# Delta memory: where a group's sixteen value projections stand among its key products and its mixing

## The chip, the cores and the metric

The kernel runs as one program on 1 core of a Trainium2 chip. The metric is the device time of one execution in microseconds (us); a version's time is the median of its runs. In the profile PE is TensorE's matmul side and PEld its weight loads, DVE is VectorE, ACT is ScalarE, POOL is GpSimd, SP is SyncE.

## The reference

The kernel computes a layer chain on x (8 x 512 tokens of 128 channels): linear attention, a top-2 expert layer, a delta memory, and a second expert layer, each with a residual sum. The change lies in the delta memory alone. Cut to what matters:

```python
def _L0_attn_b_ref(h, w_qkvb, w_o, ln_g, ln_b):          # h: layer-normed x, 8 steps x 512 sequences x 128
    qkvb = (h @ w_qkvb.T).reshape(slen, bsz, N_HEAD, 3 * D_HEAD + 1)      # 16 heads of 64
    q, k, v, beta = jnp.split(qkvb, [D_HEAD, 2 * D_HEAD, 3 * D_HEAD], axis=-1)
    q = jax.nn.elu(q) + 1.0                               # then divided by its sum; k likewise
    ...
    def step(W, xs):                                      # over the 8 steps
        v_old = jnp.einsum('bhij,bhj->bhi', W, kt)
        W = W + (bt * (vt - v_old))[..., :, None] * kt[..., None, :]
        return (W, jnp.einsum('bhij,bhj->bhi', W, qt))
    ...
    attn_out = layer_out @ w_o.T
    return _layer_norm(h + attn_out, ln_g, ln_b)
```

As only eight steps stand in a row, the kernel solves the recurrence in closed form: the output at a step is a mix of the values of that and the earlier steps, with coefficients that come from products of keys with keys and queries.

## The kernel before

The 512 sequences are cut into four groups (`NG`) of 128, each of 1024 tokens (128 sequences x 8 steps). Group g goes through these stages:

- **turn(g)**: TensorE transposes the normed tokens `h` (written by DVE's `normalize(g)`) into two PSUM banks of a ring of four (`ring`), and ACT copies them to `hT`.
- **keys_and_queries(g)**: for eight pairs of heads p, `project(p)` makes four 128x512 projections (L1692) into the ring; ACT takes their exponential (L1840), DVE combines it with the bank into `kq` (L2061, semaphore `kq_ready`), and a bank is free again when DVE has read it. `products(p)` then makes eight matmuls of key and query sums (L1699, into `b_s`) and 64 small matmuls of keys with keys and queries (L1713, into the two `g_bank`s), which ACT copies to `wide` (`gram_copy(p)`, L1831 and L1833). The next pair's L1713 waits until these copies are done. `project(p + 1)` is issued ahead of `products(p)`, so the last two products, of pairs 6 and 7, follow each other directly.
- the products go by DMA through DRAM to `coef`; DVE solves for the coefficients (`solve`, in 15 parts, most of them placed between the steps of the next group's keys), and they come back by DMA as `mix_tok`, which DVE and ACT spread into blocks (`early`; L2006 on DVE, L1854 on ACT).
- **values(g)**: sixteen 128x512 projections (L1659) of eight token chunks x two channel halves into the ring, each copied by ACT to `v` (L1811, semaphore `v_ready`). The next group's turn stands between the eighth and the ninth. Of a chunk, one half follows the other.
- **mix_values(g)**: for each pair of heads, 32 matmuls of `v` with the spread coefficients (L1752) into two ring banks, two copies by ACT (L1866, `outT`), and eight output projections (L1737).

The program order on TensorE and ACT is written out by hand: keys(0); then for m = 0 to 3: values(m), keys(m + 1), mix(m). DVE's order is written out too: between two groups' keys it holds the next group's normalization, sums of expert parts (`add_parts`, L2125), the residual and its layer norm (L105), and steps of the second expert layer's router; then come the combinations L2061 of the next keys. Inside an engine nothing overtakes. A 128x512 float32 matmul is two weight loads and two matmul records in the trace, a wait beyond an instruction's first is an instruction of its own.

## Time and profile before

| | before |
|---|---|
| time, median of 3 runs (us) | 1149.71 (1148.26 to 1153.91) |
| profiled execution: its own time (us) | 1147.46 |
| its span (us) | 1145.7 |
| PE busy in the span | 87% |
| DVE, ACT, POOL busy | 48%, 47%, 31% |
| mean granted clock of TensorE | 0.935 |

The span runs from the first to the last instruction, 1.76 us less than that execution's own time. The delta memory takes the stretch from about 490 to 920 us; the four keys stages lie at 495 to 551, 567 to 623, 666 to 718 and 776 to 826 us. In rows of the timeline a group of equal instructions is one row: start, length, engine, line, operation, what is written and read, count, and in brackets the idle time of the engine ahead of it and what ended it. "issue" is idle time in which the engine waited for nothing that the profile shows.

### The profile page before, as it was taken

How to read it: one execution, taken by the hardware profiler on the slowest of the kernel's cores; microseconds unless marked ns; L12 is line 12 of the kernel's file. 1: busy time of each engine (PE TensorE's matmuls, PEld its weight loads, DVE VectorE, ACT ScalarE, POOL GpSimd, SP SyncE). 2: the span in 40 equal slices, each digit the busy share in tenths (PEclk: the TensorE clock that was granted, in tenths of full speed). 3: DMA queues.
4: the chain of work that ended last, by engine and by line, in shares of the span. 5: the costliest groups of instructions: out<-in, count | busy, mean ns of one | idle time of the engine just before them, and what ended most of it. 6: DMA issues, size and time to landing. Idle time of an engine off the chain costs nothing.

```text
span 1145.7 us, 31835 instructions
## 1 busy us (share of the span) xinstructions
PE 991.2 (87%) x12175; PEld 731.9 (64%) x12175; DVE 552.4 (48%) x1906; ACT 544.0 (47%) x1082; POOL 359.2 (31%) x361
## 2 busy tenths in 40 slices
PE   7999999999896899789888999889989887656991
PEld 6465566665795799644445744754576777556991
DVE  5145544545543222155596577458767564130103
ACT  3534333333042455456656666736655444224770
POOL 2101223312155565410202010232141254554551
PEclk9999999999897899899999999989999898677996
DMA  8543344223131221230202201301081111112316
GB/s 220 168 90 64 89 95 94 54 59 85 31 85 48 82 75 50 65 99 3 75 3 54 62 1 40 79 19 43 19 236 46 51 49 40 52 48 70 86 37 222
DMA packets 79732, 82.78 MB, mean 72 GB/s; under 512 B 12143, under 2 KB 60100, under 8 KB 79072
## 3 DMA queue, kind: packets, MB, share of 16 engines
q1 hardware_dynamic: 65088, 58.29, 19.4%
q0 software_dynamic: 10176, 19.04, 5.9%
q10 hardware_dynamic: 4320, 3.41, 1.1%
q8 instruction: 101, 1.65, 0.6%
q14 instruction: 47, 0.39, 0.1%
HBM read 53.96 MB, written 27.64 MB: 71 GB/s over the span
## 4 chain that ended last, share of the span: by engine, by line
PE 41%; issue 5%; ACT 4%; DVE 3%; another core or an unknown queue 3%; DMA 1%; POOL 1%; SPq 0%; POOLq 0%; ACTq 0%; DVEq 0%
PE b_ring L1692 9%; PE b_ring L1267 6%; PE b_ring L1278 5%; PE b_ring L1659 5%; PE b_g L1713 4%; PE b_g L1737 4%; PE b_ring L1752 3%; PE b_s L1699 3%; ACT early L1854 2%; DMA early<-expert_parts 1%; ACT b_outT L1866 1%; DVE b_kq L2061 1%; PE b_r L241 0%; PE b_r L235 0%
## 5 line engine op out<-in xcount | busy, mean ns | idle before, releaser
L1692 PE MATMUL b_ring<-b_hT,b_qkT 128*128 128x512 f32 x256 | 120.4, 613 | 4.7 <-DVE b_kq L2061 3.4
L2061 DVE SCALAR_TENSOR_TENSOR b_kq<-b_exp,b_ring 128x512 f32<-128x512 f32 x128 | 83.4, 683 | 52.2 <-ACT b_exp L1840 50.9
L1267 PE MATMUL b_ring<-b_v,b_kq 128*128 128x128 f32 x568 | 82.0, 291 | 24.2 <-issue 16.7
L1278 PE MATMUL b_ring<-wide,b_v 128*128 x568 | 81.7, 290 | 21.0 <-ACT b_v L1293 15.8
L1267 PEld LDWEIGHTS b_ring<-b_v,b_kq 128*128 128x128 f32 x568 | 75.1, 206 | 26.3 <-issue 18.3
L271 POOL DMA_INDIRECT expert_rows<-f_route_sent,f_route_place_id x64 | 62.2, 971 | 94.8 <-DVE f_route_place_id L227 50.8
L1267 PE MATMUL a_ring<-phik 128*128 128x128 f32 x568 | 78.6, 283 | 13.6 <-ACT phik L1288 12.1
L1278 PEld LDWEIGHTS b_ring<-wide,b_v 128*128 128x128 f32 x568 | 74.6, 205 | 22.6 <-issue 22.4
L1840 ACT ACTIVATE b_exp<-b_ring 128x512 f32<-128x512 f32 x128 | 72.9, 602 | 30.2 <-PE b_ring L1692 20.0
L1692 PEld LDWEIGHTS b_ring<-b_hT,b_qkT 128*128 128x128 f32 x256 | 46.4, 192 | 59.4 <-issue 45.0
L1278 PE MATMUL a_wide<-wide,phiqT 128*128 x568 | 78.5, 283 | 5.7 <-ACT phiqT L1293 5.7
L1267 PEld LDWEIGHTS a_ring<-phik 128*128 128x128 f32 x568 | 72.1, 199 | 14.9 <-ACT phik L1288 12.7
L1244 POOL DMA_INDIRECT expert_parts<-phiqT,a_rn_wide x59 | 62.7, 1062 | 59.8 <-ACT phiqT L1308 36.3
L971 ACT ACTIVATE phik<-a_ring 128x512 f32<-128x512 f32 x64 | 38.2, 597 | 81.4 <-PE a_ring L816 79.0
L271 POOL DMA_INDIRECT expert_rows<-g_route_sent,g_route_place_id x48 | 52.7, 1097 | 75.6 <-DVE g_route_place_id L227 63.2
L1278 PEld LDWEIGHTS a_wide<-wide,phiqT 128*128 128x128 f32 x568 | 71.8, 198 | 6.7 <-issue 6.5
L1737 PE MATMUL b_g<-b_oT,b_outT 128*128 128x128 f32 x512 | 70.3, 296 | 3.2 <-ACT b_outT L1866 3.1
L1244 POOL DMA_INDIRECT expert_parts<-b_v,b_hT x56 | 57.9, 1035 | 39.7 <-issue 28.9
L1302 DVE COPY phik<-wide 128x512 f32 x71 | 30.3, 430 | 83.2 <-PE a_ring L1267 74.7
L1737 PEld LDWEIGHTS b_g<-b_oT,b_outT 128*128 128x128 f32 x512 | 64.7, 206 | 6.2 <-ACT b_outT L1866 3.7
L1293 ACT ACTIVATE b_v<-b_ring 128x512 f32<-128x512 f32 x71 | 42.6, 601 | 47.3 <-PE b_ring L1267 27.1
L1752 PE MATMUL b_ring<-early,b_v 64*64 64x64 f32 x2048 | 47.2, 226 | 20.2 <-issue 19.3
(327 smaller groups left out, 1904.5 us busy)
## 6 DMA issues: line engine op xcount, KB each, us to landing
a_rn_wide<-norm_compact SPq DMA_DIRECT2D x28, 512.0 KB, 9.9
wide<-in_L_ffn_W SPq DMA_DIRECT2D x32, 256.0 KB, 5.8
a_rn_wide<-expert_rows SPq DMA_DIRECT2D x71, 65.0 KB
b_coef<-gram_compact SPq DMA_DIRECT2D x4, 1024.0 KB, 4.8
early<-expert_parts SPq DMA_DIRECT2D x16, 256.0 KB, 4.9
b_hT<-expert_rows SPq DMA_DIRECT2D x56, 65.0 KB
x<-in_L_attn_a_x SPq DMA_DIRECT2D x8, 256.0 KB, 4.2
early<-expert_parts SPq DMA_DIRECT2D x4, 512.0 KB, 6.0
```

The costliest lines, as they stand in the source:

```text
L271: pool.indirect_dma_start(self.rows, bass.IndirectOffsetOnAxis(self.place_id[:, k, n:n + 1], 0), self.sent[:, n, k, :], None).then_inc(sel ...
L1244: pool.indirect_dma_start(self.parts, bass.IndirectOffsetOnAxis(self.blk[u][:, DIM + 1:ROW].bitcast(U32), 0), self.y[u], None, bounds_chec ...
L1267: ins = pe.matmul(self.hid_bank[j % 2][:, f * P:(f + 1) * P], self.w1_now[:, b % W1_SLOTS, f * P:(f + 1) * P], self.blkT[:, b % HID_SLOTS, ...
L1278: ins = pe.matmul(self.y_bank[j % 2][:, 0:P], self.hidT[:, b % HID_SLOTS, f, :], self.C["w2"][:, bass.ds(e, 1), f, :].rearrange("p a c -> ...
L1293: act.activation(self.hidT[:, b % HID_SLOTS, :, :], self.hid_bank[j % 2][:, :].rearrange("p (f n) -> p f n", f=FC), ACT.Relu).then_inc(sel ...
L1659: pe.matmul(value_bank(k)[:, :], hT[:, m % 2, (k // 2) * P:(k // 2 + 1) * P], C["b_vT"][:, (k % 2) * 512:(k % 2) * 512 + 512], start=True, ...
L1692: pe.matmul(ring[n % 4][:, :], w, hT[:, g % 2, half * 512:half * 512 + 512], start=True, stop=True)\
L1713: ins = pe.matmul(g_bank[hh][32 * j:32 * j + 32, a * 64:(a + 1) * 64], kq[r, p % 2, 0, c:c + 32], kq[r, p % 2, :, c:c + 32], start=True, s ...
L1737: ins = pe.matmul(g_bank[t // 4][:, (t % 4) * P:(t % 4 + 1) * P], outT[:, p % 2, t, :, :], C["b_oT"][:, p, :], start=(p == 0 and t % 4 == ...
L1752: ins = pe.matmul(ring[(2 * p + j) % 4][hh * DH:(hh + 1) * DH, :] .rearrange("c (t a b) -> c t a b", t=T, a=NTAU)[:, :, a, :], v[r, a, hd: ...
L1840: act.activation(exps[:, n % EXPS, :], ring[n % 4][:, :], ACT.Exp, bias=-1.0).then_inc(S["exp_ready"], 1)
L2061: dve.scalar_tensor_tensor(out=kq[:, p % 2, k // 2, (k % 2) * 512:(k % 2) * 512 + 512], in0=exps[:, n % EXPS, :], scalar=1.0, in1=ring[n % ...
```

## The change

Of a group's sixteen value projections, nine now stand where all sixteen stood (for group 0: five), four between the products of pairs 6 and 7 of the next group's keys (for group 0, the first four stand between those products of its own keys), and three behind the products of pair 7, ahead of the mixing. Group 3 has no keys behind it and keeps all sixteen in one piece. The turn of the next group stands behind the sixth value projection instead of the eighth. The order of the sixteen is new: first the eight chunks of channels 0 to 511, then the eight of channels 512 to 1023. The waits follow the new use of the ring; the mixing's first two pairs each wait for the copies that free their banks.

```diff
+        def value_bank(m, k):
+            return ring[k % 4 if k < EARLY or m == NG - 1 else (k - EARLY) % 4 if k < BESIDE_LAST else k - BESIDE_LAST + 1]
+        def values_beside(g):
+            return (0, 0, 4) if g == 0 else (g - 1, EARLY, BESIDE_LAST)
+        def values_ahead(m):
+            return 0 if m else 4, EARLY if m + 1 < NG else 16
...
+            def values(m, first, end):
+                more = m + 1 < NG
+                for k in range(first, end):
+                    if k == TURN_AT and more:
+                        pe.wait_ge(S["v_ready"], 16 * m + TURN_AT)
                         turn(m + 1)
...
-                    pe.matmul(value_bank(k)[:, :], hT[:, m % 2, (k // 2) * P:(k // 2 + 1) * P],
-                              C["b_vT"][:, (k % 2) * 512:(k % 2) * 512 + 512], start=True, stop=True)\
+                    pe.matmul(value_bank(m, k)[:, :], hT[:, m % 2, (k % 8) * P:(k % 8 + 1) * P],
+                              C["b_vT"][:, (k // 8) * 512:(k // 8) * 512 + 512], start=True, stop=True)\
...
                 if g > 0:
-                    pe.wait_ge(S["v_ready"], 16 * g)
+                    pe.wait_ge(S["v_ready"], 16 * (g - 1) + EARLY)
...
                     products(p)
+                    if p == PAIRS - 2:
+                        values(*values_beside(g))
...
             for m in range(NG):
-                values(m)
+                values(m, *values_ahead(m))
                 if m + 1 < NG:
                     keys_and_queries(m + 1)
+                    values(m, BESIDE_LAST, 16)
                 mix_values(m)
```

`EARLY`, `BESIDE_LAST` and `TURN_AT` are 9, 13 and 6. ACT's order follows: four value copies ahead of `gram_copy(7)`, three behind it and ahead of `b_beta` and `outT`. On DVE, POOL and SP nothing moves.

TensorE from the products of pair 6 in keys(1) to the first mixing matmuls of group 0, before:

```order
L1713 MATMUL b_g<-b_kq 32x64 [waits b_kq_ready,b_gram_read0,b_gram_read1]
L1713 MATMUL b_g<-b_kq 32x64 x63
L1699 MATMUL b_s<-b_kq,head_ind 32x256 [waits b_kq_ready]
L1699 MATMUL b_s<-b_kq,head_ind 32x256 x7
L1713 MATMUL b_g<-b_kq 32x64 [waits b_kq_ready,b_gram_read0,b_gram_read1]
L1713 MATMUL b_g<-b_kq 32x64 x63
L1752 MATMUL b_ring<-early,b_v 64x8x8 [waits b_spread_built,b_v_ready,b_kq_ready]
L1752 MATMUL b_ring<-early,b_v 64x8x8 x63
```

The same place now (L1674 are the value projections, L1714 and L1728 the two kinds of products, L1770 the mixing):

```order
L1728 MATMUL b_g<-b_kq 32x64 [waits b_kq_ready,b_gram_read0,b_gram_read1]
L1728 MATMUL b_g<-b_kq 32x64 x63
L1674 MATMUL b_ring<-b_vT,b_hT 128x512 [waits b_kq_ready] x4
L1714 MATMUL b_s<-b_kq,head_ind 32x256 [waits b_kq_ready]
L1714 MATMUL b_s<-b_kq,head_ind 32x256 x7
L1728 MATMUL b_g<-b_kq 32x64 [waits b_kq_ready,b_gram_read0,b_gram_read1]
L1728 MATMUL b_g<-b_kq 32x64 x63
L1674 MATMUL b_ring<-b_vT,b_hT 128x512 [waits b_v_ready] x3
L1770 MATMUL b_ring<-early,b_v 64x8x8 [waits b_v_ready,b_spread_built,b_kq_ready]
L1770 MATMUL b_ring<-early,b_v 64x8x8 x31
L1770 MATMUL b_ring<-early,b_v 64x8x8 [waits b_v_ready]
```

Four value projections have come between the two products, three between the last product and the mixing, and the mixing's second pair has a wait of its own.

ACT at the same place, from the last exponentials of keys(1) to the first spreading of group 0, before:

```order
L1840 ACTIVATE b_exp<-b_ring 128x512 [waits b_kq_ready,b_kq_full] x4
L1831 COPY wide<-b_g 128x8x2x32 [waits b_gram_done]
L1833 COPY wide<-b_g 128x8x2x32
L1831 COPY wide<-b_g 128x8x2x32 [waits b_gram_done]
L1833 COPY wide<-b_g 128x8x2x32
L1845 ACTIVATE b_beta<-b_sums 128x128 [waits b_beta_logit]
L1866 COPY b_outT<-b_ring 128x8x64 [waits b_mixed_full] x4
L1854 ACTIVATE early<-b_mix_tok,b_own 128x256 [waits b_mixed_full,b_tok_loaded]
```

And now (L1830 are the value copies, L1850 and L1852 the copies of the products, L1888 `outT`, L1876 the spreading):

```order
L1859 ACTIVATE b_exp<-b_ring 128x512 [waits b_kq_ready,b_kq_full] x4
L1850 COPY wide<-b_g 128x8x2x32 [waits b_gram_done]
L1852 COPY wide<-b_g 128x8x2x32
L1830 COPY b_v<-b_ring 128x512 [waits b_v_full] x4
L1850 COPY wide<-b_g 128x8x2x32 [waits b_gram_done]
L1852 COPY wide<-b_g 128x8x2x32
L1830 COPY b_v<-b_ring 128x512 [waits b_v_full] x3
L1867 ACTIVATE b_beta<-b_sums 128x128 [waits b_beta_logit]
L1888 COPY b_outT<-b_ring 128x8x64 [waits b_mixed_full] x4
L1876 ACTIVATE early<-b_mix_tok,b_own 128x256 [waits b_mixed_full,b_tok_loaded]
```

Three value copies now stand between the last copies of the products and the `outT` copies that lead to the spreading.

TensorE between the mixing of group 0 and the keys of group 2, before:

```order
L1659 MATMUL b_ring<-b_vT,b_hT 128x512 [waits b_outT_ready]
L1659 MATMUL b_ring<-b_vT,b_hT 128x512 x3
L1659 MATMUL b_ring<-b_vT,b_hT 128x512 [waits b_v_ready] x4
L1640 MATMUL b_ring<-ident,b_h 128x2x8x8 [waits b_h_ready,b_v_ready]
...
L1659 MATMUL b_ring<-b_vT,b_hT 128x512 [waits b_v_ready] x2
L1659 MATMUL b_ring<-b_vT,b_hT 128x512 [waits b_hT_ready] x2
L1659 MATMUL b_ring<-b_vT,b_hT 128x512 [waits b_v_ready] x4
L1682 MATMUL b_s<-b_hT,b_betaT 32x256 [waits b_sums_read,b_v_ready,b_hT_ready]
```

And now (L1651 are the turn's transposes, L1697 the first matmuls of the keys stage):

```order
L1674 MATMUL b_ring<-b_vT,b_hT 128x512 [waits b_outT_ready]
L1674 MATMUL b_ring<-b_vT,b_hT 128x512 x3
L1674 MATMUL b_ring<-b_vT,b_hT 128x512 [waits b_v_ready] x2
L1651 MATMUL b_ring<-ident,b_h 128x2x8x8 [waits b_h_ready,b_v_ready]
...
L1674 MATMUL b_ring<-b_vT,b_hT 128x512 [waits b_v_ready] x2
L1674 MATMUL b_ring<-b_vT,b_hT 128x512 [waits b_hT_ready]
L1697 MATMUL b_s<-b_hT,b_betaT 32x256 [waits b_sums_read,b_v_ready,b_hT_ready]
```

Seven projections have gone from this place, two from ahead of the turn and five from behind it.

## Rows read from the trace of the kernel before

**Rows 1.** The page: busy time; a DMA queue's packets, MB, share of 16 engines

```profile
PE 991.2 (87%) x12175; PEld 731.9 (64%) x12175; DVE 552.4 (48%) x1906; ACT 544.0 (47%) x1082; POOL 359.2 (31%) x361
...
q8 instruction: 101, 1.65, 0.6%
```

**Rows 2.** Timeline, DVE: the first combination of keys(1), keys(2) and keys(3)

```profile
569.24 0.69 DVE L2061 SCALAR_TENSOR_TENSOR b_kq<-b_exp,b_ring 128x512 f32<-128x512 f32 x1 [4.55 <-ACT b_exp L1840]
...
668.50 0.69 DVE L2061 SCALAR_TENSOR_TENSOR b_kq<-b_exp,b_ring 128x512 f32<-128x512 f32 x1 [3.13 <-ACT b_exp L1840]
...
778.17 0.69 DVE L2061 SCALAR_TENSOR_TENSOR b_kq<-b_exp,b_ring 128x512 f32<-128x512 f32 x1 [0.72 <-ACT b_exp L1840]
```

**Rows 3.** Timeline, TensorE: the eighth projection of keys(1)

```profile
575.80 1.12 PE L1692 MATMUL b_ring<-b_hT,b_qkT 128*128 128x512 f32 x2 [2.15 <-DVE b_kq L2061]
```

**Rows 4.** The chain of waits (start, length): group 3's values; groups: ACT's value copies

```profile
865.99 13.83 PE b_ring L1659 x32
...
L1811 ACT COPY b_v<-b_ring 128x512 f32<-128x512 f32 x64 | 37.2, 592 | 28.4 <-PE b_ring L1659 27.9 <-issue 0.3
```

**Rows 5.** Timeline, TensorE: end of keys(1), start of the mixing of group 0

```profile
617.09 1.06 PE L1699 MATMUL b_s<-b_kq,head_ind 128*32 128x256 f32 x12
618.70 0.63 PE L1699 MATMUL b_s<-b_kq,head_ind 128*32 128x256 f32 x4 [0.55 <-issue]
619.25 1.43 PE L1713 MATMUL b_g<-b_kq 64*32 64x64 f32 x123
622.96 0.31 PE L1713 MATMUL b_g<-b_kq 64*32 64x64 f32 x5 [2.27 <-issue]
623.19 2.07 PE L1752 MATMUL b_ring<-early,b_v 64*64 64x64 f32 x123
626.51 0.34 PE L1752 MATMUL b_ring<-early,b_v 64*64 64x64 f32 x5 [1.24 <-issue]
```

**Rows 6.** Timeline, ACT: the same stretch

```profile
623.31 1.07 ACT L1831 COPY wide<-b_g 128x512 f32<-128x512 f32 x1 [4.19 <-PE b_g L1713]
...
625.07 0.33 ACT L1845 ACTIVATE b_beta<-b_sums 128x128 f32<-128x128 f32 x1
...
626.81 1.07 ACT L1866 COPY b_outT<-b_ring 128x512 f32<-128x512 f32 x2 [0.45 <-PE b_ring L1752]
627.77 5.16 ACT L1854 ACTIVATE early<-b_mix_tok,b_own 128x256 f32<-128x256 f32 x8
```

**Rows 7.** Timeline, TensorE and ACT: end of keys(2), then of keys(3)

```profile
714.40 1.07 PE L1699 MATMUL b_s<-b_kq,head_ind 128*32 128x256 f32 x16
...
720.18 1.16 PE L1752 MATMUL b_ring<-early,b_v 64*64 64x64 f32 x64 [1.82 <-issue]
724.08 0.33 PE L1752 MATMUL b_ring<-early,b_v 64*64 64x64 f32 x5 [1.08 <-issue]
...
725.29 5.16 ACT L1854 ACTIVATE early<-b_mix_tok,b_own 128x256 f32<-128x256 f32 x8
...
822.56 1.07 PE L1699 MATMUL b_s<-b_kq,head_ind 128*32 128x256 f32 x16
...
831.55 5.16 ACT L1854 ACTIVATE early<-b_mix_tok,b_own 128x256 f32<-128x256 f32 x8
```

**Rows 8.** Timeline, TensorE: the end of keys(0), and gaps inside keys(0) and keys(2)

```profile
545.42 0.63 PE L1699 MATMUL b_s<-b_kq,head_ind 128*32 128x256 f32 x5
547.06 1.05 PE L1699 MATMUL b_s<-b_kq,head_ind 128*32 128x256 f32 x11 [1.01 <-issue]
...
550.95 0.33 PE L1713 MATMUL b_g<-b_kq 64*32 64x64 f32 x12 [1.52 <-issue]
...
514.49 2.84 PE L1692 MATMUL b_ring<-b_hT,b_qkT 128*128 128x512 f32 x6 [0.95 <-issue]
...
520.90 0.42 PE L1713 MATMUL b_g<-b_kq 64*32 64x64 f32 x23 [1.35 <-issue]
...
689.96 0.33 PE L1713 MATMUL b_g<-b_kq 64*32 64x64 f32 x11 [1.31 <-issue]
```

More of the change, by code:

```diff
@@ L1464, in res_of @@
             return late_res if m == 2 else res
[L1466 to L1467 removed]
+        EARLY, BESIDE_LAST, TURN_AT = 9, 13, 6
+        def value_bank(m, k):
[4 more added lines that the diff above has]
+            return 0 if m else 4, EARLY if m + 1 < NG else 16
         block = ctx.enter_context(nc.Block())
@@ L1642, in turn @@
                     ins.then_inc(S["hT_full"], 1)
[L1644 to L1657 removed]
+            def values(m, first, end):
[3 more added lines that the diff above has]
+                        pe.wait_ge(S["v_ready"], 16 * m + TURN_AT)
+                        turn(m + 1)
+                    if k < 4:
+                        if m == 0:
+                            pe.wait_ge(S["kq_ready"], 29 + k)
+                        elif k == 0:
+                            pe.wait_ge(S["outT_ready"], 16 * m)
+                    elif more and k == EARLY - 1:
+                        pe.wait_ge(S["hT_ready"], 2 * (m + 1) + 1)
+                    elif more and EARLY <= k < BESIDE_LAST:
+                        pe.wait_ge(S["kq_ready"], 32 * (m + 1) + 29 + k - EARLY)
+                    elif more and k >= BESIDE_LAST:
+                        pe.wait_ge(S["v_ready"], 16 * m + k - 2)
+                    else:
                         pe.wait_ge(S["v_ready"], 16 * m + k - 3)
[L1659 to L1660 removed]
+                    pe.matmul(value_bank(m, k)[:, :], hT[:, m % 2, (k % 8) * P:(k % 8 + 1) * P],
+                              C["b_vT"][:, (k // 8) * 512:(k // 8) * 512 + 512], start=True, stop=True)\
                         .then_inc(S["v_full"], 1)
@@ L1663, in values @@
                         routing(routes_of_mixing(1)[1], 2)
-                if m == NG - 1:
+                if not more:
                     routing(routes_of_mixing(2)[1], 2)
@@ L1802, in turned, with values @@
                              ring[q][0:DIM - 1, :].rearrange("c (t b) -> c t b", t=4)).then_inc(S["hT_ready"], 1)
-            def values(m):
-                if m == 0:
+            def values(m, first, end):
+                if m == first == 0:
                     act.wait_ge(S["parts_added"], 6)
-                for k in range(16):
-                    if k == 8 and m + 1 < NG:
+                for k in range(first, end):
+                    if k == TURN_AT and m + 1 < NG:
                         turned(m + 1)
                     act.wait_ge(S["v_full"], 16 * m + k + 1)
-                    act.copy(v[:, k // 2, (k % 2) * 512:(k % 2) * 512 + 512], value_bank(k)[:, :]).then_inc(S["v_ready"], 1)
+                    act.copy(v[:, k % 8, (k // 8) * 512:(k // 8) * 512 + 512], value_bank(m, k)[:, :]).then_inc(S["v_ready"], 1)
                     if m == 2 and k == 3:
@@ L1842, in keys_and_queries @@
                         gram_copy(n // 4 - 1)
+                values(*values_beside(g))
                 gram_copy(PAIRS - 1)
+                if g > 0:
+                    values(g - 1, BESIDE_LAST, 16)
                 act.wait_ge(S["beta_logit"], g + 1)
@@ L1888, in _ @@
             for m in range(NG):
-                values(m)
+                values(m, *values_ahead(m))
                 if m + 1 < NG:
```

18 lines of the change are left out of this document (2 added, 16 removed).

## The prediction

> **What bounds the kernel now.** I read the page first: TensorE is busy for 87% of the span, twice as long as any other engine [rows 1], and the chain of waits names it most often. So the timelines of TensorE's idle stretches in the delta memory came next. They are of three kinds, and the change touches all of them.
>
> The first kind is hardly seen yet. Between two groups' keys DVE has a long list of its own; then it waits for the first exponential: 4.55 us ahead of keys(1), 3.13 ahead of keys(2), 0.72 ahead of keys(3) [rows 2]. These are DVE's reserves. As soon as they are used up, TensorE waits for DVE, since its ring has four banks and DVE empties them; it does so already at the eighth projection of keys(1), for 2.15 us [rows 3].
>
> The second kind is where the products of pairs 6 and 7 and the mixing follow each other (I call it the joint). There TensorE waits for ACT's copies of the products and, more, for nothing that the trace shows: 0.55, 2.27 and 1.24 us in joint 1 [rows 5], 1.01 and 1.52 in joint 0 [rows 8], 1.82 and 1.08 in joint 2 [rows 7].
>
> The third kind is the same gap inside the key loops: 0.95 and 1.35 us in keys(0), 1.31 in keys(2) [rows 8], none in the other two.
>
> These gaps come at a fixed count. In rows 5 the records between one gap and the next are 4 + 123 = 127, then 5 + 123 = 128, each with a weight load, so with the waits 256 instructions. The instruction queue brought 101 packets of 1.65 MB / 101 = 16 KB, and 24,350 matmuls and loads make 241 to a packet [rows 1]. So I read the gaps as ends of blocks of 256 instructions where the next block hasn't come. From one late block to the next took 622.96 - 618.70 = 4.26 us, 626.51 - 622.96 = 3.55 [rows 5], 550.95 - 547.06 = 3.89 [rows 8], 724.08 - 720.18 = 3.90 [rows 7]. I take 3.9: TensorE can't run 256 instructions in less. The products of one pair are 288 and need 1.00 + 1.41 us by their starts and ends, so two of them in a row run into it.
>
> The Trainium skill (Runtime: NRT & Kernel Launch, section "Instruction fetch mechanics") says that the stream is refilled in blocks of 256 instructions while the current one runs, and that the cost of crossing a block's end is mostly hidden. The block's size agrees with the 127 and 128 records above; that the cost is hidden does not hold in the joints. By that rule nothing but waits would be left in the sums below, which is the first rival.
>
> **The change, part by part.** Sixteen values take 13.83 us on TensorE, 0.864 each; a copy by ACT takes 0.59 [rows 4]. TensorE's work stays the same, no DMA is moved, and DVE, POOL and SP keep their order. So the change can only win what it covers, and pays what it uncovers.
>
> *The starts of the keys.* Eleven values (group 0) and seven each (groups 1 and 2) leave the stretch ahead of keys(1), (2) and (3): 9.5, 6.0 and 6.0 us. TensorE then reaches the keys earlier by more than DVE's reserve, and DVE's list isn't shorter, as it begins with the end of the mixing (or of keys(0)). So the gains are the reserves: 4.55 + 3.13 + 0.72 = **8.40 us** [rows 2]. The rest of the 21.5 us becomes waiting for DVE. The turn behind the sixth value now waits for that value's copy, and in group 0 for DVE's normalization; both, and the ninth value's copy ahead of the keys, lie under the same wait for DVE and cost nothing as long as it lasts.
>
> *Joint 0* (time 0: the end of the products of pair 6). Four values until 3.46, products of pair 7 until 3.46 + 1.00 + 1.41 = 5.87. Before, with both gaps, it took 5.8 (545.42 to 550.95 + 0.33 [rows 8]). A block ends in the third value, at about 1.9, later than 547.06 - 545.42 = 1.64, when the next one was there before; the one after it has 3.9 us until its turn at about 5.7. So the four values are free: **+0.1**, and +1.5 if a gap as before (1.52) stays.
>
> *Joint 1.* Time 0 is 617.09 [rows 5]. The four values wait for the last combinations, which were done before that time. Values until 3.46, L1714 until 4.46, L1728 until 5.87; ACT's copies of pair 6 are done by then. Counted along the order, one block ends at the start of L1728 and the next inside the first of the three values: 4.46 + 3.9 = 8.4 us until it is there, 8.0 with some credit for the slow stretch ahead. The three values then end at 8.0 + 2.2 = 10.2, ACT has copied the last at 11.0, and needs 0.33 for beta and 4 x 0.53 for the four `outT` copies [rows 6]: the spreading L1854 begins at 13.5. Before it began at 627.77 - 617.09 = 10.68 [rows 6]. The mixing hangs on ACT's spreading from there on, so this is the shift: **+2.9**. Without any late block ACT alone sets it: 5.87 + 0.1 + 1.76 (the copies of pair 7, 623.31 to 625.07) + 3 x 0.59 + 2.47 = 12.0, +1.3. If the gap of 1.24 comes again on top: +4.1.
>
> *Joint 2.* Time 0 is 714.40. The block that ends near L1728's start is the same; the next ends just behind the three values, at 5.87 + 2.59 = 8.5, when it has come (4.5 + 3.9 = 8.4). The mixing starts at 8.6 instead of 720.18 - 714.40 = 5.78, +2.8; behind it the order, and the gap of 1.08, are as before [rows 7]. **+2.6**, between +1.7 without that gap and +3.0.
>
> *Joint 3.* Time 0 is 822.56. Here little was lost: the spreading began at 831.55, 8.99 later [rows 7]. Now the values, products and values take 3.46 + 2.41 + 2.59 = 8.46, with about 0.5 for a block that ends in the second value: the mixing starts at 9.1, and from there the spreading is 725.29 - 720.18 = 5.11 away as in joint 2, or 4.0 without its gap: 14.2 or 13.1. **+4.6**, between +3.0 (ACT alone: 12.0) and +5.2.
>
> *The key loops.* With seven values taken out ahead of each, the blocks' ends fall 28 instructions elsewhere (counted along the order, in keys(3) almost where they fell in keys(0), in keys(2) likewise). Whether the next block is late is not told by that alone: keys(1) and keys(3) had no gap. From none in all three (-1.31) to keys(0)'s two in each (3 x 2.30 - 1.31 = +5.6); I take **+2.0**, somewhat over the mean of the four loops (3.61 / 4 = 0.9 each, which gives +1.4).
>
> Group 3's values stay in one piece; the mixing of group 3 may start a copy (0.59) earlier at most, taken as 0.
>
> Sum: -8.4 + 0.1 + 2.9 + 2.6 + 4.6 + 2.0 = **+3.8 us**; all low ends -3.7, all high ends +11.0. On the profiled execution's 1147.46 that is 1151.3. That execution lay 2.25 under the median of the runs; on the median it is **1153.5**.
>
> **The rivals.** *All gaps are covered.* If the slow values give every block time to come, and the loops have no gap, the joints cost what ACT and TensorE need: 0 + 1.3 + 1.7 + 3.0 - 1.3 - 8.4 = -3.7, 1146.0. For it: 4 values of 4 instructions are 3.5 us in which hardly any instruction is used. Against: the blocks' ends fall ahead of the dense products, not behind them, in joints 1 and 2. It can't be much faster than that, as 21.5 us of work were moved and only 8.4 of them won at the starts.
>
> *The blocks are late in the loops too* (slower). Place: keys(1) to keys(3), second and third pair, where a block's end now falls at the start of L1728. Price: 1.3 to 2.3 us in each loop, as in keys(0) and keys(2) before; with the joints' high ends +6 to +11: 1156 to 1160.5. It decides from the point where two of three loops have their gaps and one joint its gap of 1.1 to 1.2 as well. For it: 1.35 and 1.31 were measured where a block's end stood so. Against: half the loops had none.
>
> *The shift doesn't carry through the mixing.* ACT waited 0.45 us for TensorE ahead of its second `outT` pair in joint 1 [rows 6], so the two are near each other there; where TensorE is the bound, ACT's extra copies cost nothing. With 0.45 in each of three joints that takes back 1.4 us: 1152.1, inside the forecast. Against: the spreading of 5.16 us follows at once [rows 6], and TensorE's next pairs wait for it.
>
> **How the numbers follow.** A measurement of this kernel tells about 0.5% from no change: 5.7 us, 1144.0 to 1155.4. Forecast, 1150 to 1155.4: 0.58, with the third rival. All covered, 1146 to 1150: 0.15, of which 0.04 for a gain over 5.7 from something that I don't see. Late in the loops, over 1155.4: 0.27. Faster 0.04, same 0.69, slower 0.27. The range for 8 in 10 leaves out a tenth at each end: 1147 to 1160.
>
> **What would show it.** Right: DVE's idle time ahead of L2061 in keys(1) to (3) gone, and TensorE waiting there for DVE, 5 us and more in keys(1) and keys(3); joint 0 as long as before; from the end of the products of pair 6 to the spreading 13.6, 13.5 and 13.6 us; DVE's time from the end of a mixing to its first combination unchanged. Wrong: if DVE reaches the keys sooner than its list allows (then the starts win more), if joint 3 costs under 3 us, or if the key loops have no gap at all.

## The result and the profile after

The changed kernel is slower by 1.3%: 1168.57 us against 1152.37 as medians, ratio 1.0133, interval 1.0103 to 1.0163. The forecast of +3.8 us became about +15 (1.33% of 1152.37); that lies over the range. Its profiled execution has a span of 1164.8 us, 19.1 over the 1145.7 of before. I cut both spans at the same events (the first combination of a keys stage, the end of the products of pair 6, the start of the spreading, the last mixing product) and set a second profile of the same changed kernel beside them (run e9_again, below). A loop runs from the first combination of a keys stage to the end of the products of pair 6, a joint from there to the spreading (joint 0: to the end of the products of pair 7):

```
difference to the profile of before, us        forecast   after   second profile
ahead of keys(1), after keys(0), and its loop     0       -1.9     -3.5
starts of keys(1), keys(2), keys(3)             -8.4      -9.2     -9.3
joint 0                                         +0.1      +1.9     +1.8
joint 1                                         +2.9      +4.0     +4.1
joint 2                                         +2.6      +2.9     +2.6
joint 3                                         +4.6      +7.0     +6.4
loops of keys(1), (2), (3)                      +2.0      +9.3     +7.8
spreading of group 2 to the last mixing product  0        -1.0     -2.8
behind the last mixing product                   0        +6.1     +2.0
sum                                             +3.8     +19.1     +9.3
```

The starts and joint 2 are nearly as forecast; joint 0, joint 1, joint 3, the loops and the tail are not. Single executions of the changed kernel lie between 1157.99 and 1171.61 us, and the two profiles on either side of the +15.

The page is as in [rows 1]: the work is the same, the span longer.

```profile
PE 997.3 (86%) x12175; PEld 733.6 (63%) x12175; DVE 551.7 (47%) x1906; ACT 544.1 (47%) x1082; POOL 359.1 (31%) x361
...
q8 instruction: 101, 1.65, 0.6%
```

The first combinations on DVE (timeline; the line is now L2083). The idle time in brackets of [rows 2] is gone from all three rows:

```profile
564.62 1.88 DVE L2083 SCALAR_TENSOR_TENSOR b_kq<-b_exp,b_ring 128x512 f32<-128x512 f32 x3
...
666.62 0.67 DVE L2083 SCALAR_TENSOR_TENSOR b_kq<-b_exp,b_ring 128x512 f32<-128x512 f32 x1
...
779.35 0.67 DVE L2083 SCALAR_TENSOR_TENSOR b_kq<-b_exp,b_ring 128x512 f32<-128x512 f32 x1
```

What the change won beyond DVE's reserves is now waiting of TensorE (timeline, TensorE, keys(1) and keys(3)); [rows 3] had 2.15 us of it:

```profile
565.36 2.84 PE L1707 MATMUL b_ring<-b_hT,b_qkT 128*128 128x512 f32 x6 [1.69 <-DVE b_kq L2083]
571.56 1.84 PE L1707 MATMUL b_ring<-b_hT,b_qkT 128*128 128x512 f32 x2 [3.35 <-DVE b_kq L2083]
...
780.07 5.37 PE L1707 MATMUL b_ring<-b_hT,b_qkT 128*128 128x512 f32 x8 [3.11 <-DVE b_kq L2083]
```

Look at the lengths too: two records of L1707 took 1.12 us in [rows 3], and eight usually take 3.70; here two take 1.84 and eight 5.37. The granted clock says why (windows: length, TensorE's busy time and instructions, clock, DMA share, GB/s):

```profile
777.00:780.00 3.00, 0.00 (x0) 1.00 0.11 37
780.50:783.40 2.90, 2.90 (x4) 0.50 0.14 46
...
794.00:795.80 1.80, 0.00 (x0) 1.00 0.00 0
797.50:800.60 3.10, 3.10 (x5) 0.51 0.04 17
```

Behind the 3 idle us TensorE ran at half its clock, 1.2 instead of 2.4 GHz, and again behind the gap at 794. The prediction has nothing of this.

Joint 1 (timeline, TensorE, then ACT's spreading). Against [rows 5] the 2.27 us gap is gone, but 0.76 stands inside the last three values, and the gap ahead of the last five mixing products is longer than before's 1.24:

```profile
614.37 3.70 PE L1674 MATMUL b_ring<-b_vT,b_hT 128*128 128x512 f32 x8
618.00 1.07 PE L1714 MATMUL b_s<-b_kq,head_ind 128*32 128x256 f32 x16
...
621.86 2.31 PE L1674 MATMUL b_ring<-b_vT,b_hT 128*128 128x512 f32 x5 [0.76 <-issue]
624.10 2.08 PE L1770 MATMUL b_ring<-early,b_v 64*64 64x64 f32 x123
627.74 0.33 PE L1770 MATMUL b_ring<-early,b_v 64*64 64x64 f32 x5 [1.57 <-issue]
```

```profile
629.01 5.16 ACT L1876 ACTIVATE early<-b_mix_tok,b_own 128x256 f32<-128x256 f32 x8
```

Joint 3 (timeline, TensorE), where [rows 7] had 8.99 us from 822.56 to the spreading. Here it is 845.56 - 829.57 = 15.99, with gaps of 1.62 and 1.25:

```profile
829.57 3.71 PE L1674 MATMUL b_ring<-b_vT,b_hT 128*128 128x512 f32 x8
833.20 1.07 PE L1714 MATMUL b_s<-b_kq,head_ind 128*32 128x256 f32 x16
...
837.12 0.42 PE L1728 MATMUL b_g<-b_kq 64*32 64x64 f32 x22 [1.62 <-issue]
837.48 2.84 PE L1674 MATMUL b_ring<-b_vT,b_hT 128*128 128x512 f32 x6
...
843.87 0.70 PE L1770 MATMUL b_ring<-early,b_v 64*64 64x64 f32 x33 [1.25 <-issue]
```

```profile
845.56 0.78 ACT L1876 ACTIVATE early<-b_mix_tok,b_own 128x256 f32<-128x256 f32 x1
```

And the loops (timeline, TensorE; keys(2), then keys(3)). Before, keys(2) had one gap of 1.31 [rows 8] and keys(3) none; keys(1), which had none either, now has one of 1.24, at 590:

```profile
688.69 2.31 PE L1707 MATMUL b_ring<-b_hT,b_qkT 128*128 128x512 f32 x5 [0.34 <-issue]
...
695.66 0.42 PE L1728 MATMUL b_g<-b_kq 64*32 64x64 f32 x22 [2.44 <-issue]
...
795.90 5.29 PE L1707 MATMUL b_ring<-b_hT,b_qkT 128*128 128x512 f32 x8 [2.00 <-issue]
...
805.03 0.43 PE L1728 MATMUL b_g<-b_kq 64*32 64x64 f32 x25 [1.68 <-issue]
```

### The profile page after: what moved, and what is told of

Its sections match the earlier page's. It is cut to its first block, busy times and chain, and to the rows that moved or that the text cites. A ratio compares the mean times of both kernels' runs of the same rounds, so it can differ in the third digit from the quotient of the medians.

```text
span 1164.8 us, 31835 instructions
## 1 busy us (share of the span) xinstructions
PE 997.3 (86%) x12175; PEld 733.6 (63%) x12175; DVE 551.7 (47%) x1906; ACT 544.1 (47%) x1082; POOL 359.1 (31%) x361
## 4 chain that ended last, share of the span: by engine, by line
PE 38%; DVE 5%; issue 4%; ACT 4%; another core or an unknown queue 4%; DMA 2%; SPq 1%; POOL 0%; ACTq 0%; POOLq 0%; DVEq 0%
PE b_ring L1707 8%; PE b_ring L1267 6%; PE b_ring L1278 5%; PE b_g L1753 4%; PE b_g L1728 4%; PE b_ring L1674 3%; PE b_ring L1770 3%; PE b_s L1714 3%; ACT early L1876 2%; DMA early<-expert_parts 1%; DVE b_kq L2083 1%; ACT b_outT L1888 1%; PE b_r L241 1%; DVE b_outT L105 1%
## 5 line engine op out<-in xcount | busy, mean ns | idle before, releaser
L1707 PE MATMUL b_ring<-b_hT,b_qkT 128*128 128x512 f32 x256 | 123.3, 623 | 12.7 <-DVE b_kq L2083 9.7
L2083 DVE SCALAR_TENSOR_TENSOR b_kq<-b_exp,b_ring 128x512 f32<-128x512 f32 x128 | 83.4, 683 | 50.9 <-ACT b_exp L1859 49.5
L1707 PEld LDWEIGHTS b_ring<-b_hT,b_qkT 128*128 128x128 f32 x256 | 46.8, 194 | 69.1 <-issue 45.8
L1267 PEld LDWEIGHTS a_ring<-phik 128*128 128x128 f32 x568 | 72.4, 200 | 15.4 <-ACT phik L1288 13.4
L1244 POOL DMA_INDIRECT expert_parts<-phiqT,a_rn_wide x59 | 62.5, 1059 | 61.9 <-ACT phiqT L1308 38.0
L1850 ACT COPY wide<-b_g 128x512 f32<-128x512 f32 x32 | 33.5, 1047 | 69.9 <-PE b_g L1728 69.9
L1293 ACT ACTIVATE phiqT<-a_ring 128x512 f32<-128x512 f32 x71 | 42.5, 599 | 44.6 <-PE a_ring L1267 39.8
```

What stands on the lines that cost most here:

```text
L1244: pool.indirect_dma_start(self.parts, bass.IndirectOffsetOnAxis(self.blk[u][:, DIM + 1:ROW].bitcast(U32), 0), self.y[u], None, bounds_chec ...
L1267: ins = pe.matmul(self.hid_bank[j % 2][:, f * P:(f + 1) * P], self.w1_now[:, b % W1_SLOTS, f * P:(f + 1) * P], self.blkT[:, b % HID_SLOTS, ...
L1293: act.activation(self.hidT[:, b % HID_SLOTS, :, :], self.hid_bank[j % 2][:, :].rearrange("p (f n) -> p f n", f=FC), ACT.Relu).then_inc(sel ...
L1707: pe.matmul(ring[n % 4][:, :], w, hT[:, g % 2, half * 512:half * 512 + 512], start=True, stop=True)\
L2083: dve.scalar_tensor_tensor(out=kq[:, p % 2, k // 2, (k % 2) * 512:(k % 2) * 512 + 512], in0=exps[:, n % EXPS, :], scalar=1.0, in1=ring[n % ...
```

## The experiments

Three theories stood against each other. Theory 1, the clock: TensorE's new waits for DVE halve it, and that is the excess. Theory 2, the blocks: ends of blocks of 256 instructions fall at other places, and more blocks are late (the next one hasn't come when TensorE reaches the end, and it stands for nothing that the views show). Theory 3, plain work: each value in a joint simply costs its 0.86 us. For the runs the bounds of the value loops got one number per group (`EARLY` where the part ahead of the keys ends, `BESIDE_LAST` where the part between the products of pairs 6 and 7 ends, the rest behind pair 7; `FIRST` is how many of group 0 stand in joint 0). The changed kernel is `4, (9, 9, 9, 16), (13, 13, 13, 16)`. Ratios are to the kernel before on the same chip.

### One group after another

```diff
+        FIRST, EARLY, BESIDE_LAST = 0, (16, 16, 16, 16), (16, 16, 16, 16)   # e1_order
+        FIRST, EARLY, BESIDE_LAST = 4, (16, 16, 16, 16), (16, 16, 16, 16)   # e2_joint0
+        FIRST, EARLY, BESIDE_LAST = 4, (9, 16, 16, 16), (13, 16, 16, 16)    # e3_joints01
+        FIRST, EARLY, BESIDE_LAST = 4, (9, 9, 16, 16), (13, 13, 16, 16)     # e4_joints012
```

> All sixteen values of every group stay in one piece ahead of the next keys; only their order (one channel half behind the other) and the turn behind the sixth value are as in the changed kernel. Theory 1 (the clock: TensorE's new waits for DVE at the starts of keys(1) and keys(3) halve its clock) and theory 2 (the blocks: late blocks of 256 instructions at the new places of their ends) both expect no change: no value moves past a key product, no block's end moves. Ratio to before 0.997 to 1.003. If it is slower by 0.5% or more, both miss the order's own cost.

> Only the four values of group 0 stand between the last two key products of keys(0); all other values of groups 0 to 2 are ahead of the keys as before. Start of keys(1): four values are 3.46 us, less than DVE's reserve of 4.55, so DVE still waits for about 1.1 us at its first combination and TensorE does not wait longer for DVE than before. Joint 0 costs 7.64 - 5.86 = 1.8 as in the changed kernel. Theory 1: clock stays whole in keys(1); -3.46 + 1.8 = -1.7 us. Theory 2: the block that is late in joint 0 (1.32) is late here too; the same -1.7, ratio 0.9985.

> As the changed kernel in groups 0 (four values in joint 0, seven in joint 1); groups 1 and 2 keep all sixteen ahead of the keys. In the changed kernel the first value of group 1 came 1.3 us later than before, so +1.3 there. Theory 1: keys(1) has its fall of the clock right behind TensorE's wait of about 3.4 us, keys(2) and keys(3) have none beyond before's; the end +1.3, ratio 1.001. Theory 2: joint 1 14.6 us long (10.7 before), a gap of 1.2 at the end of the products of pair 2 in keys(1); keys(2) and (3) and their joints as before; the end +1.3 too. Against both: a tail behind the mixing of group 3 that is several us longer.

> As the changed kernel in groups 0 and 1; group 2 keeps all sixteen values ahead of keys(3). In the changed kernel the first value of group 2 came 2.0 us later than before. Theory 1: keys(3) then starts without a wait of 3 us for DVE, its clock stays whole, the loop is 44.4 us as before instead of 50.2, joint 3 9.0 instead of 16.0; the end +2.0, ratio 1.002. Theory 2: the blocks' ends in keys(3) are those of before, where none was late: also 44.4, 9.0, +2.0. Where the excess of the changed kernel is spread over all groups, this run is still 1.007 or more.

Measured: 0.9995 (0.9954 to 1.0036), 0.9989 (0.996 to 1.0017), 1.0012 (0.9979 to 1.0045), 1.0023 (0.9989 to 1.0058). All four came as expected in time, which decides nothing between theories 1 and 2, as both expected the same, and none of the four is told from no change. Groups 0 and 1 together cost 2.6 us, between -1.3 and +6.7, and most of the rest, 1.0133 - 1.0023 = 0.011 or 12 to 13 us, belongs to group 2: its seven values win at most 1.5 us at the start of keys(3) and cost the loop and the joint behind it.

Inside the profiles two expectations were wrong. In e2 DVE still waited 3.27 us ahead of keys(1), not 1.1: with no wait for DVE above it the turn behind the sixth value isn't free. TensorE waited 1.91 us there for DVE's normalization, and in e1 DVE's waits ahead of keys(1) to (3) are 5.47, 4.03 and 1.68, each about 0.9 longer than in [rows 2]. And in e4, with nothing moved there, loop 3 took 46.2 us, not 44.4, and joint 3 12.1, not 9.0. Over seven profiles in which group 2's values stay ahead of keys(3) the joint took 8.1, 8.9, 11.1, 11.1, 11.6, 12.0 and 12.1: the same instructions with their block ends in the same places (after 117, 244 and 371 records from the first small product of pair 6). In five of them the blocks at the first two places were late (3.0 to 4.0 us together), in the two shortest only the third, in the mixing (0.58 and 1.25). The 8.99 of [rows 7] was a lucky draw; against the mean, 10.7, the seven values cost joint 3 4.6 to 5.2 us, not 6.4 to 7.0.

### Is it the clock?

```diff
                 project(0)
+                for i in range({3: 6}.get(g, 0)):       # e5, e6; {1: 6, 3: 6} in e13, e14
+                    pe.matmul(s_bank[:, 0:N], C["ident"][:, :], hT[:, g % 2, 0:N], ...)   # N = 256 or 2
```

> The changed kernel, with six products of 128x256 more in keys(3), between its first four projections and the fifth, where TensorE waits 3.1 us for DVE (their result is overwritten). Six take about 6 x 0.43 = 2.6 us, so they fit in the wait. Theory 1 (clock): the granted clock stays at 1.0 behind the wait, the eight projections that took 5.37 us take 3.70, and loop 3 is at least 1.7 us shorter than in the same kernel with six tiny products. Theory 2 (blocks): the clock behind the wait makes no difference to the end of the loop; loop 3 as long as with tiny products, within 0.5 us. Total against the changed kernel: -1.7 to -3.4 by theory 1, 0 by theory 2 (both plus what the 24 instructions more do to the blocks).

> The same with six products of 128x2: as many instructions, so the same blocks, but hardly any work. Theory 1: the clock falls to 0.5 right behind the wait as in the changed kernel (780.5 to 783.7 there), the first eight projections behind the wait take about 5.4 us. Theory 2: the same loop 3 as with the large products.

> The changed kernel with six products of 128x256 more between the first four projections and the fifth, in keys(1) and in keys(3). Theory 1: TensorE doesn't stand idle for 3 us in either, the granted clock stays at 1.0 behind both waits; against the same kernel with tiny products 1.3 to 1.7 us less in loop 3 (5.37 - 3.70 at most), and 0 to 1.7 in loop 1, where DVE is behind anyway: 1.3 to 3.4 us in all, ratios 0.001 to 0.003 apart. Theory 2: no difference.

> The same with tiny products (128x2) in both loops: the same blocks, idle TensorE. Theory 1: the clock falls to 0.5 behind both waits, for about 3 us each; 1.3 to 3.4 us longer than with busy waits. Theory 2: the same time as with busy waits. Either way the blocks' ends are 24 instructions off from the changed kernel's in keys(1) and keys(2) and 48 in keys(3) and behind it; the last such shift (24 in keys(3)) took 5 us off.

Measured: in keys(3) alone, busy 1.0061 (1.0035 to 1.0087), idle 1.0080 (1.0045 to 1.0115); in both loops, busy 1.0034 (1.0012 to 1.0056), idle 1.0053 (1.0027 to 1.0079). Both pairs point the same way by 0.0019 (2.2 us), less than their intervals; theory 1's 1.3 to 3.4 us are neither shown nor excluded by that. The profiles disagree: loop 3 took 44.5 us with busy and 48.7 with idle waits in e5 and e6, as theory 1 had it (at least 1.7 apart) and against theory 2 (0.5 at most), but 45.4 and 45.6 in e13 and e14, as theory 2 had it. The size is bounded all the same: the changed kernel lies 1.33% and 1.24% over before, and the full clock behind the waits takes back about 0.2%, by the intervals at most some 0.5%.

The mechanism is there: in keys(3) the clock stayed at 1.0 with busy waits in both runs, and fell to 0.5 with idle waits in both. The rows show why its price at that place is mostly hidden. Timeline of TensorE in keys(3), first e5 (busy), then e6 (idle); L1735 are the products put in:

```profile
783.23 2.75 PE L1735 MATMUL b_s<-b_hT,ident 128*128 128x256 f32 x12
786.51 1.12 PE L1708 MATMUL b_ring<-b_hT,b_qkT 128*128 128x512 f32 x2 [0.53 <-DVE b_kq L2087]
787.94 1.13 PE L1708 MATMUL b_ring<-b_hT,b_qkT 128*128 128x512 f32 x2 [0.30 <-DVE b_kq L2087]
789.54 1.98 PE L1708 MATMUL b_ring<-b_hT,b_qkT 128*128 128x512 f32 x4 [0.48 <-issue]
```

```profile
780.99 1.12 PE L1708 MATMUL b_ring<-b_hT,b_qkT 128*128 128x512 f32 x2 [1.90 <-DVE b_kq L2087]
782.41 4.54 PE L1708 MATMUL b_ring<-b_hT,b_qkT 128*128 128x512 f32 x6 [0.30 <-DVE b_kq L2087]
...
796.89 0.33 PE L1729 MATMUL b_g<-b_kq 64*32 64x64 f32 x12 [1.58 <-issue]
```

With its full clock TensorE only waits for DVE in small pieces (0.53 and 0.30). At the start of a loop DVE sets the pace (in the changed kernel it is idle for 0.3 of the 5.33 us of the first pair), and the half clock lies beneath it. The starts of DVE's combinations tell it best. Here is the time from the first combination of one pair to the first of the next, in keys(3) (worked out from every fourth row of the timeline of that line):

```
                          pair 0-1   1-2   2-3   3-4   4-5
before                      5.38    5.95  5.47   6.09  5.99
e1, e2, e3, e4 and e11      5.35-9  5.95  5.48   6.06  6.01
after                       5.33    5.95  7.10  10.33  6.00
second profile of after     5.34    5.95  7.11   8.64  6.00
e5 busy                     5.34    5.95  5.47   6.06  6.01
e6 idle                     5.34    6.32  7.88   6.06  6.01
e13 busy both               5.34    5.95  6.41   6.08  6.02
e14 idle both               5.34    5.95  6.58   6.08  6.02
```

Six kernels in which group 2's values weren't moved agree to 0.04 us. In the changed kernel pairs 0 and 1, where the clock was halved behind the wait, lose nothing at all; in e6 the second column lost 0.37. The loss comes in the third and fourth column, where the gaps for nothing stand: +1.6 and +2.6 in both profiles. The 1.7 us more in the first profile (10.33 against 8.64) is the second fall of the clock, behind the late block at 794. The second profile has that late block too (1.99 us), but not the fall; there TensorE sets the pace, and eight records took 5.29 us against 3.59. So theory 1 falls as the main cause: the half clock behind a wait for DVE costs 0 to 0.4 us in these columns, a fall behind a late block 1.7. Whether the half clock also makes later blocks late stays open: e6 has late blocks of 1.58 and 1.32 us in loop 3 where e5, the same stream, has none, and e13 and e14 have one each, of 0.79 and 0.54.

That the gaps are late blocks is seen in the trace itself, by its records of DMA packets. The instruction queue brings 101 packets of 16 KB [rows 1]. The three gaps of [rows 5] end at 618.70, 622.96 and 626.51; the last packet before each landed at 617.32, 621.64 and 625.06, 1.3 to 1.5 us earlier. In all 18 profiles the loops and joints have 172 such gaps of more than 0.5 us, up to 2.98, and each ends 1.15 to 1.60 us behind the landing of a packet. The short gap of 0.48 us in e5's rows is none of them: the last packet had landed 27 us before. The packets also show what differs in joint 3 among the seven profiles: behind the end of pair 6's products the next packet starts after 0.64 us in the two short ones and after 3.1 in the five long ones. Why, the records don't say.

That the places of the block ends matter is shown by the idle runs, which hardly do more than shift the stream: 24 and 48 useless instructions took the changed kernel from 1.0133 and 1.0124 to 1.0080, inside the intervals, and to 1.0053, clear of both. In e14 all seven values of group 2 stand in joint 3 and no block is late there (timeline, TensorE):

```profile
828.80 3.70 PE L1675 MATMUL b_ring<-b_vT,b_hT 128*128 128x512 f32 x8
832.43 1.07 PE L1715 MATMUL b_s<-b_kq,head_ind 128*32 128x256 f32 x16
833.43 1.49 PE L1729 MATMUL b_g<-b_kq 64*32 64x64 f32 x128
834.85 2.84 PE L1675 MATMUL b_ring<-b_vT,b_hT 128*128 128x512 f32 x6
837.62 1.16 PE L1774 MATMUL b_ring<-early,b_v 64*64 64x64 f32 x64
```

From the end of pair 6 to the spreading that is 12.6 us, as in e5, e6 and e13: about what I had worked out as ACT's own bound, 12.0, and only 1.9 over the mean without these values, though they are 6 us of work. Against the shortest of the seven, 8.1 with one late block, it is 4.5. So theory 3 doesn't hold as it stands: what a value costs depends on the late blocks that its move brings or takes away. In exchange joints 1 and 2 were longer here and in e13 (15.2 to 16.6 us against 13.4 to 14.8 in the changed kernel's profiles), with late blocks of their own.

### The parts of group 2, and the same kernel again

```diff
+        FIRST, EARLY, BESIDE_LAST = 4, (9, 9, 12, 16), (13, 13, 16, 16)     # e7_four3
+        FIRST, EARLY, BESIDE_LAST = 4, (9, 9, 13, 16), (13, 13, 13, 16)     # e8_three3
```

> The changed kernel, but group 2's last seven: only four stand between the last two key products of keys(3); the three that stood behind them are back ahead of keys(3). Without group 2's seven the kernel was 1.002 of before, with them 1.013. Theory 3 (plain work: joint 3 has no waiting of TensorE to cover, so every value there adds its own 0.86 us, and the start gives back only DVE's reserve, 0.7 to 1.7 us): joint 3 + 3.5, start -1.5, together 1.0023 + 0.0017 = 1.004. Theory 1: TensorE's wait for DVE is about 3.46 - 1.6 = 1.9 us; if that halves the clock too, 1.7 us more, 1.0055. Theory 2: the late block at the end of the products of pair 7 stays; 1.003 to 1.006.

> The changed kernel, but of group 2's last seven only the three behind the last product stay there; the four between the last two products are back ahead of keys(3). Theory 3: joint 3 + 2.6, start -1.5: 1.0033. Theory 1: TensorE's wait for DVE is about 1 us, the clock stays whole: the same 1.0033. Theory 2: with no values ahead of the products of pair 7 the pairs 6 and 7 stand back to back again, their block is late as in the runs without group 2's values: 1.0033 to 1.005.

> The changed kernel once more, instruction for instruction, for a second profile and a second ratio beside the kernel before on one chip. If its profile was a usual one: ratio 1.013, loop 3 near 50 us, joint 3 near 16, 239 us behind the last mixing product. If its excess over the runs with four or three of group 2's seven (231.5 behind the mixing) was chance: 1.005 to 1.009, and a tail of 231 to 235 us.

Measured: 1.0042 (1.0014 to 1.0071), 1.0074 (1.0044 to 1.0105), and for the unchanged copy 1.0124 (1.0086 to 1.0162). The four between the products cost what theory 3 gave for them, but not in its way: joint 3 was 10.6 us, the mean of the runs without them; the loss was in the loop (7.12 us where the third column above has 5.48). The three behind the last product cost more than all three theories said (1.0033, and up to 1.005 by theory 2, which its interval still touches): in the profile three blocks were late around them (1.53, 1.27 and 2.12 us), and behind the last the clock was at half for the three values, which took 4.53 us instead of 2.84. That three values cost more than four is not shown, as the two intervals overlap; that the loss stands at the late blocks is.

The copy's ratio stands for the usual time of the changed kernel. Its profile has the gaps in joints and loops again at the same places, but a tail of 235.2 us. The first profile's 239.3 was of one execution: a stretch of the last stage that ran at full clock in before ran at half, and then the router's products waited for ACT, for which they waited 3.74 us in the copy too (windows of before and of after, then the timeline of after):

```profile
920.80:924.20 3.40, 3.40 (x32) 1.00 0.36 97
```

```profile
933.80:937.20 3.40, 3.40 (x18) 0.52 0.32 82
```

```profile
947.68 1.88 PE L241 MATMUL b_r<-w_r,g_route_xnT 128*128 128x8 f32 x8 [4.49 <-ACT g_route_xnT L256]
```

### Can the gaps be removed?

```diff
-                    if p + 1 < PAIRS:
-                        project(p + 1)
+                    if p + 1 < PAIRS:
+                        project(p + 1, (0, 1))
                     products(p)
 ...
                     for a in range(NTAU):
+                        if a == NTAU // 2 and p + 1 < PAIRS:
+                            project(p + 1, (2, 3))
```

> The kernel before, in which two of a pair's four projections stand between the two halves of the products L1713 of the pair ahead; no value moves, the work is the same. Between two ends of blocks then always lie four slow projections. Theory 2 (late blocks in dense products): the gaps for nothing inside the loops (0.95 and 1.35 in keys(0), 1.31 in keys(2), and those of 1.2 to 2.5 seen in other runs near the ends of keys(3)) go; 2 to 8 us less, ratio 0.993 to 0.998. Theory 1 (clock): no change, 1.000. Against both: the products end later, and ACT's copies with them; if TensorE comes to wait for those, slower by 0.5 us per pair, 1.01.

> The changed kernel with the projections spread in the same way. Theory 2: the gaps for nothing in its key loops go (0.73 + 1.62, 1.24, 0.34 + 2.44, 1.89 + 1.68: 9.9 us in all; those in the joints stay); -6 to -10 us against the changed kernel, ratio to before 1.003 to 1.008. Theory 1: the clock still falls behind the waits for DVE, the gaps were side effects; ratio 1.010 or more. Theory 3 (plain work in joints): its 10 to 11 us in the joints less the starts' 8 to 9 stay, 1.003 or more in any case.

Measured: on the kernel before 1.0032 (1.0007 to 1.0058), on the changed one 1.0065 (1.0037 to 1.0093). In both no late block is left inside the loops, so two projections ahead of each dense half do give the next block its time. Yet before became slower, where theory 2 had expected 0.993 to 0.998: TensorE now reaches the next pair's products ahead of their combinations (timeline of e10, keys(1)):

```profile
572.29 1.07 PE L1699 MATMUL b_s<-b_kq,head_ind 128*32 128x256 f32 x16 [3.01 <-DVE b_kq L2063]
...
579.90 1.07 PE L1699 MATMUL b_s<-b_kq,head_ind 128*32 128x256 f32 x16 [1.13 <-DVE b_kq L2063]
```

From the first combination to the spreading, keys(1) with its joint takes 62.5 us, before 58.5, where no late block stood in the loop. There a wait for DVE came in without a gap to pay for it. The changed kernel won about 7 us net (1.0065 against 1.0124 on the same chip), but not in its loops, which in the profiles are 195.5 us together and 192.9 in the copy: joint 0 took 6.1 us instead of 7.6 and joint 3 12.6 instead of 15.3, both without a late block.

### A version that beats both

```diff
+        FIRST, EARLY, BESIDE_LAST, TURN_AT = 4, (16, 12, 16, 16), (16, 16, 16, 16), 8   # e11_part
+        ... the same, with the last two of each four between the halves of L1728        # e15_inside
+        FIRST, EARLY, BESIDE_LAST, TURN_AT = 4, (14, 12, 14, 16), (16, 16, 16, 16), 8   # e16, placed so
```

> A version from the steps so far: four values of group 0 in joint 0, four of group 1 in joint 2, nothing else moved (turn behind the eighth value, as before; one channel half behind the other). Both starts lie within DVE's reserves (4.55 and 3.13): -3.46 and -3.1; joint 0 + 1.8, joint 2 between + 0.5 and + 2. Theories 1 and 3: TensorE waits no longer for DVE than before, total -2.8 to -4.3 us, ratio 0.996 to 0.9975. Theory 2: the same, unless the new block ends in keys(2) (each 16 instructions earlier) are late by more than before's 1.3: up to 0.999.

> The version with four values in joint 0 and four in joint 2 (0.996), in which two of each four stand in the middle of the products L1728 of pair 7 and not ahead of pair 7. Theory 2: the four values then part the dense products, the late block of 1.32 us in joint 0 goes (7.6 to about 6.3), joint 2 from 12.3 to 11.0 - 12.3; -1.3 to -2.6 us, ratio to before 0.994 to 0.9955. Theory 3: the values cost their own time wherever they stand: no change, 0.996.

> The same and two more values of group 0 in joint 1 and two of group 2 in joint 3, each on its own side of the first half of pair 7's products. Starts: 1.55 more in keys(1), 0.7 in keys(3) (all that is left of DVE's reserves). Theory 2: in both joints a late block of 1.2 to 2.5 us stood anyway, so 1.73 us of values between the halves cost at most 0.5; -1.2 to -2.2 us against the run before, 0.993. Theory 3: 2 x 1.73 - 2.2 = +1.2, 0.997.

Measured: 0.9963 (0.994 to 0.9986), 0.9953 (0.9931 to 0.9975), 0.9956 (0.993 to 0.9982). All three beat before, by 4 to 5 us; they can't be told from each other, and the times of the last two decide nothing between theories 2 and 3. They move about as many values as DVE's reserve takes up, and the turn is back behind the eighth value. What two values in the middle of the products do is plain in joint 0 (timeline, TensorE, e11, then e15):

```profile
545.03 1.07 PE L1717 MATMUL b_s<-b_kq,head_ind 128*32 128x256 f32 x16
546.03 1.31 PE L1731 MATMUL b_g<-b_kq 64*32 64x64 f32 x108
548.66 0.41 PE L1731 MATMUL b_g<-b_kq 64*32 64x64 f32 x20 [1.32 <-issue]
```

```profile
547.83 1.07 PE L1717 MATMUL b_s<-b_kq,head_ind 128*32 128x256 f32 x16
548.83 0.86 PE L1734 MATMUL b_g<-b_kq 64*32 64x64 f32 x64
549.62 1.98 PE L1677 MATMUL b_ring<-b_vT,b_hT 128*128 128x512 f32 x4
551.53 0.70 PE L1734 MATMUL b_g<-b_kq 64*32 64x64 f32 x47
```

The late block is gone, and joint 0 is 6.4 us instead of 7.6. In the twelve profiles of kernels with all four values ahead of pair 7 and no spread projections that block was late, by 1.3 to 1.9 us; in e15 and e16, with two values inside the products, it wasn't, nor in e12. That a block's crossing is mostly hidden, as the Trainium skill has it (Runtime: NRT & Kernel Launch, section "Instruction fetch mechanics"), holds in e15's joint 0 and not in e11's: the same instructions in another order.

## Why the prediction was wrong, point by point

- *Starts, -8.4.* Right: -9.2 and -9.3, DVE's reserves to the last 0.1 us in keys(1) and keys(2) (-4.6, -3.1); keys(3) gave 1.5 instead of 0.72. "Costs nothing as long as it lasts" held as well: both waits lie under DVE's. The half clock behind them, which I hadn't seen coming, lies under the same bound for the first two pairs. Of waits of 5 us and more, keys(1) had them, keys(3) had 3.1.
- *Joint 0, +0.1.* The step "the four values are free" failed: +1.9, because the block that ends in the values is followed by one that ends 108 records into L1728 and is late by 1.32: the 3.9 us from one block to the next were taken to be enough at about 5.7. The +1.5 named for "if a gap as before stays" was the case that came. e15 shows that the values are nearly free when that block isn't late.
- *Joints 1 and 2, +2.9 and +2.6.* The late block came in joint 1's three values as forecast; its size was off by the gap "on top" (+4.0 and +4.1, its high end). Joint 2 came at +2.9 and +2.6, with a gap of 0.81 and 0.53 in the mixing instead of 1.08.
- *Joint 3, +4.6.* Its length was forecast as 13.6 us and is 15.9 and 15.3: a late block of 1.62 and 1.35 at the end of pair 7's products stands where about 0.5 was put for one in the values. Against the one profile that I had that is 7.0 and 6.4. That it is 4.6 to 5.2 against the mean of seven profiles is luck: the baseline of 8.99, with only one late block, was too low by nearly as much.
- *The key loops, +2.0.* The step that failed most. "Somewhat over the mean of the four loops" put a mean of the gaps of one profile where the late blocks of the new stream cost +9.3 and +7.8. In keys(3) two blocks are late where none was, +4.2 of combinations' time in both profiles, and once 1.7 more for the clock; in keys(2) one gap of 1.31 became 2.78 and 2.76, +1.6; in keys(1) one block is late by 1.24 and 1.51 where none was, +1.9 and +2.0. This is the rival *blocks late in the loops too*; its place was nearly right (second to fourth pair), and its price, 1.3 to 2.3 us in each loop, fits keys(1) and keys(2); it was too small for keys(3) (5.8 and 4.2), and so its 1160.5 was too low. Nor are the 3.9 us from one late block to the next the bound as which they were taken: [rows 5] themselves have 3.55, and the other runs go down to 3.35. Part of it is the baseline again: from the first combination to the end of pair 6 keys(3) took 45.6 us in the mean of the seven profiles and 44.5 in the one of before.
- *Group 3 and what follows, 0.* Between -2.8 and +6.1 in single executions, and 230.5 to 237.0 us behind the mixing in all other runs: no effect of the change that these runs show.
- *The first rival* (all gaps covered) is refuted: it would have been faster than before. *The third* (the shift doesn't carry through the mixing) did not come: the joints were hardly shorter than forecast (13.4 us in joint 2 of the copy) or longer, and from the spreading to the last product the mixings of groups 0 and 1 took 19.3 and 29.0 us before and, in the two profiles, 19.4 and 29.1, 19.3 and 28.8.

What stays open is why a block in the same place is late in one execution and not in the next, what the half clock behind the waits adds to that (the two pairs of runs leave up to some 5 us), and how the 15 us divide between loops, joints and chance in the mean of many executions: two profiles of the changed kernel differ by 9.8 us.

## What to carry to other kernels

Before moving work off an engine's list, find out how long the next engine can use the time: here DVE's reserves were 4.55, 3.13 and 0.72 us, moving 3.46 us under the first two won 0.4 to 0.5%, and moving 6 to 9.5 us under all three lost 1.3%. Where dense runs of small products fill whole instruction blocks, a move shifts the block ends of what follows, and even the same stream has other gaps in the next execution, so one profile's gaps are no baseline: take several. Slow instructions between dense ones can give the next block its time (joint 0 of e15), as long as the dense ones don't come to wait for another engine by it (e10).

## What the runs showed that was not expected

- Useless instructions made the kernel faster: six tiny products in each of two loops brought 1.0133 and 1.0124 down to 1.0053 (1.0027 to 1.0079); with six in one loop it was 1.0080 (1.0045 to 1.0115).
- The granted clock fell to half behind an idle stretch of 3.1 us in both profiles of the changed kernel, and behind an idle stretch of 2.0 us (up to 795.9) in one of them and not in the other. Filling the wait kept the clock in keys(3) in both runs; in e13's keys(1) it fell all the same, at 574 us.
- The same instruction stream had joint 3 at 8.1 us in one kernel's profile and at 12.1 in another's: whether a block is late is not settled by where its end stands.
